# Issuing four weight chunks from ScalarE's DMA queue beside SyncE's in a two-layer macaron transformer

## The chip, the cores and the metric

One Trainium2 chip, eight cores, the same program on each. The time is the device time in microseconds (us) of the slowest core for one execution; several executions were timed and their median is given.

## What is computed

The input is 16 sequences of 256 rows of 128 numbers, in 32-bit floats. Every stage normalizes its rows and adds its result to them:

```
x = x + 0.5 * ffn0(layernorm(x))     # 8 experts, top 2 by sigmoid score, which scales the input; h = relu(up)^2
x = x + attn0(layernorm(x))          # 16 heads, rotary part, one null key, causal
x = x + 0.5 * ffn0(layernorm(x))
x = x + 0.5 * ffn1(layernorm(x))     # 8 experts, top 2 by softmax, h = relu(up + b1)
x = x + attn1(layernorm(x))          # 16 heads, bias by relative position, causal
x = x + 0.5 * ffn1(layernorm(x))
```

`ffn0` has 8 experts of 256 hidden columns, `ffn1` 8 of 512. Both are used twice with the same weights.

## The kernel before

Each core takes two sequences, called streams 0 and 1, through all six stages (`STAGES`, line 29). The two streams are independent, and their steps are interleaved so that one stream's arithmetic fills the other's waits. The order on each engine is written out by hand: every engine has generators for its parts of the work (one for each stream, some for splitting weights and preparing constants), and `in_turn` (lines 113 to 118) advances the generator whose number stands next in the engine's string in `TURNS` (lines 89 to 110). For ScalarE the string begins `002222020220200000`: 0 is stream 0, 2 is the splitting of the first layer's weights (`split_hi`). For VectorE it begins `004003333333330333`: 0 is stream 0, 3 is `split_lo` of the first layer, 4 the constants. All five engines are in order, and they meet through semaphores alone.

Matmuls get 32-bit accuracy from pairs of rounded parts: each matrix is split into a high part, rounded by ScalarE (`split_hi`, line 1011), and a low part, the difference, taken in two halves by VectorE for the first layer (`split_lo`, lines 1018 and 1020). The weights of a layer arrive in eight chunks, alternately up and down (`chunks`, lines 997 to 1001): chunk n is an up chunk for even n, a down chunk for odd n. A chunk of the first layer is 128 partitions by 512 numbers, 256 KB; of the second layer 512 KB. Each chunk has its own semaphore `f.loaded[n]`, on which `split_hi` waits.

All transfers are issued by SyncE (SP), in this order (lines 1036 to 1046): the rows of x of stream 0 (line 1038); `first`, the constants needed at once (identity, gate weights and others, line 1039); the eight chunks of the first layer (line 1005); the rows of stream 1 (line 1041); six later constants (line 1043); eleven for the attentions (line 1045); the eight chunks of the second layer (line 1005). Then SP waits until VectorE has prepared the curves of the position bias, and stores them to DRAM four times (line 1050); before the first attention's rotary step VectorE (line 787) and GpSimd (line 704) wait until those stores have landed.

The first stage of stream 0 begins thus. VectorE takes the statistics of the rows (line 141) and subtracts the mean (line 152). TensorE transposes them with the identity from `first` (line 173), ScalarE copies the result to SBUF as xT (line 180), TensorE multiplies by the gate weights (line 273), ScalarE takes the exponential (line 321), and VectorE does the routing (lines 427 to 449). In ScalarE's order the first four chunks are cast after the exponential; in VectorE's order the low halves follow the routing. TensorE's first up matmul (line 232) waits for the low part of the first up chunk. The functions that the diff touches:

Of the kernel before, what the change touches and what calls it, by code (L numbers as in the profile page):

```python
# [21 lines left out]
P = 128  # L22
# [90 lines left out]
def in_turn(engine, parts):  # L113

    for p in parts:
        next(p)
    for turn in TURNS[engine]:
        next(parts[int(turn)], None)
# [58 lines left out]
def norm_act(nc, act, s, n):  # L177
    yield
    act.wait_ge(s.xT_psum, n + 1)
    nc.scalar.copy(s.norm.xT[:, :], s.ps[:, 0, 0:T]).then_inc(s.xT_ready, 1)  # L180
# [11 lines left out]
def first_step(f, c):  # L192

    return c * f.nj if f.layer == 0 else 2 * f.other_nj + (c - 2) * f.nj


def by_vector(f, j):

    return j % LO_EVERY[f.layer] == 0 or j == f.nj - 1
# [8 lines left out]
def lo_ready(eng, s, f, c, j):  # L208
    vector = by_vector(f, j)
    earlier = 0 if f.layer == 0 else f.other_lo[vector]  # L210
    eng.wait_ge(s.lo_vector if vector else s.lo_pool, earlier + lo_steps(f, c, j, vector))
# [91 lines left out]
def ffn_act(nc, act, s, g, f, n, c):  # L303
    m, J0 = s.ffn, first_step(f, c)

    def copy_weights(two):
        act.wait_ge(s.wb_full, c * E // 2 + two + 1)
        if two >= 2:

            act.wait_ge(s.scaled_full, J0 + (two - 1) * f.nb)  # L310
        nc.scalar.copy(m.wb[:, two % 2, :], s.ps[:, 2, :]).then_inc(s.wb_copied, 1)  # L311

    yield from norm_act(nc, act, s, n)
    yield
    if f.layer == 0:
        act.wait_ge(s.gate_psum, c + 1)

        act.wait_ge(s.rstd_ready, n + 1)
        for t in range(ST):
            here = slice(t * E, (t + 1) * E)  # L320
            i = nc.scalar.activation(m.gexp[:, here], s.ps[:, 1, here], ACT.Exp, scale=s.norm.rstd[:, t:t + 1])
        i.then_inc(s.gate_exp, 1)
    else:
        act.wait_ge(s.gate_in, c - 1)
        nc.scalar.activation(m.gexp[:, :], m.gsub[:, :], ACT.Exp).then_inc(s.gate_exp, 1)
    yield
    act.wait_ge(s.wT_psum, c + 1)
    nc.scalar.copy(m.wT[0:WR, :], s.ps[0:WR, 1, T:2 * T]).then_inc(s.wT_ready, 1)
    yield
    copy_weights(0)  # L330
    for j in range(f.nj):
        yield
        if j % f.nb == 0 and j + f.nb < f.nj:
            copy_weights(j // f.nb + 1)
            yield
        act.wait_ge(s.scaled_full, J0 + j + 1)
        if j >= NH:
            act.wait_ge(s.down_done, J0 + j - NH + 1)
        rounded = ACT.Square if f.layer == 0 else ACT.Relu
        nc.scalar.activation(m.h_hi[:, j % NH, :], m.scaled[:, j % NS, :], rounded).then_inc(s.hi_full, 1)  # L340
        if f.layer == 0 or not by_vector(f, j):
            if j >= NH:
                yield
                lo_ready(act, s, f, c, j - NH)
            nc.scalar.activation(m.h[:, j % NH, :], m.scaled[:, j % NS, :], rounded).then_inc(s.h_full, 1)  # L345
    yield
    if f.b2 is not None:
        act.wait_ge(s.y_full, c - 1)
    act.wait_ge(s.down_done, J0 + f.nj)
    nc.scalar.copy(m.yT[:, :], s.ps[:, 3, 0:T]).then_inc(s.yT_ready, 1)  # L350
# [503 lines left out]
def whole(t):  # L854
    return {2: lambda: t[:, :], 3: lambda: t[:, :, :], 4: lambda: t[:, :, :, :]}[len(t.shape)]()
# [6 lines left out]
def instances():  # L862

    seen = {"ffn": 0, "attn": 0}
    for n, kind in enumerate(STAGES):
        yield n, kind, seen[kind[:-1]]
        seen[kind[:-1]] += 1


def program(nc, a, out):  # L870

    ctx = ExitStack()
    with ctx:
# [27 lines left out]
        def ffn_layer(layer, nb, other_nb, stack, **own):  # L901
            name = f"ffn{layer}"
            up, down = (split_matrices(f"{name}_{x}", E * nb, stack) for x in ("up", "down"))
            return group(layer=layer, nb=nb, nj=E * nb // 2, other_nj=E * other_nb // 2, up=up, up_hi=up[1], up_lo=up[2],
                         down=down, down_hi=down[1], down_lo=down[2], hi_done=sem(f"{name}_hi"), lo_done=sem(f"{name}_lo"),
                         loaded=[sem(f"load_{name}_{n}") for n in range(2 * E * nb // (2 * nb))], chunk=2 * nb, **own)
# [7 lines left out]
        with ExitStack() as brief:  # L914
            f0 = ffn_layer(0, 2, 4, brief, gate=view["gate0"], b1=None, b2=None, scale=0.5, expert_bias=view["expert_bias"])
# [81 lines left out]
        def chunks(f):  # L997

            for n in range(2 * E * f.nb // f.chunk):
                blocks = slice(n // 2 * f.chunk, (n // 2 + 1) * f.chunk)  # L1000
                yield f"{('up', 'down')[n % 2]}{f.layer}", n, blocks, [x[:, blocks, :] for x in (f.up, f.down)[n % 2]]

        def load_chunks(eng, f):
            for name, n, blocks, (raw, _, _) in chunks(f):
                eng.dma_start(raw, a[name].rearrange("p (n m) -> p n m", m=P)[:, blocks, :]).then_inc(f.loaded[n], 16)  # L1005

        def split_hi(act, f):
            for _, n, _, (raw, hi, _) in chunks(f):
                yield
                act.wait_ge(f.loaded[n], 16)  # L1010
                nc.scalar.copy(hi, raw).then_inc(f.hi_done, 1)
# [10 lines left out]
        def of_stream(s, eng, ffn, attn, before):  # L1022

            for n, kind, c in instances():
                f = layers[kind]
                stage = (attn if kind.startswith("attn") else ffn)(s, f, n, c)
                next(stage)
                yield
                if kind in before:
                    eng.wait_ge(*before[kind])  # L1030
                yield from stage
# [3 lines left out]
        @block.sync  # L1035
        def _(sp):
            rows = a["x"].rearrange("(s t p) d -> s p t d", p=P, t=ST)
            sp.dma_start(streams[0].x[:, :, :], rows[0]).then_inc(streams[0].loaded, 16)
            sp.dma_start(first[:, :], a["first"]).then_inc(load_const, 16)
            load_chunks(sp, f0)  # L1040
            sp.dma_start(streams[1].x[:, :, :], rows[1]).then_inc(streams[1].loaded, 16)
            for dst, name in later_constants:
                sp.dma_start(whole(dst), a[name]).then_inc(load_later, 16)
            for dst, name in for_attention:
                sp.dma_start(whole(dst), a[name]).then_inc(load_attn, 16)
            load_chunks(sp, f1)

            sp.wait_ge(curve_step, 3)
            for n in range(4):
                sp.dma_start(curves_dram[:, n, :, :], curves[:, n:n + 1, :].broadcast_to([H, COPIES, T])).then_inc(curves_stored, 16)  # L1050
            sp.wait_ge(curves_stored, 64)

            for s in streams:
                sp.wait_ge(s.x_done, 3)
            for table, curve in ((table_k, 0), (table_q, 2)):
                for kind in range(2):
                    for at in range(0, P, COPIES):
                        shifted = bass.AP(curves_dram, (curve + kind) * COPIES * T + P - 1 - at, [[T - 1, COPIES], [4 * COPIES * T, H], [1, P]])
                        sp.dma_start(table[at:at + COPIES, :, kind * P:(kind + 1) * P], shifted).then_inc(load_tables, 16)
            out_rows = out.rearrange("(s t p) d -> s p t d", p=P, t=ST)  # L1060
            for s in streams:
                sp.wait_ge(s.x_done, len(STAGES))
                sp.dma_start(out_rows[s.number], s.x[:, :, :]).then_inc(stored, 16)
            sp.wait_ge(stored, 16 * STREAMS)
# [54 lines left out]

        @block.scalar  # L1120
        def _(act):
            in_turn("scalar", [of_stream(s, act, lambda s, f, n, c: ffn_act(nc, act, s, g, f, n, c),
                               lambda s, f, n, b: attn_act(nc, act, s, g, f, n, b), {}) for s in streams]
                    + [split_hi(act, f0), split_hi(act, f1)])
# [94 lines left out]
```

## Time and profile before

| | |
|---|---|
| median of 3 timed runs | 298.94 us (298.25 to 300.78) |
| the profiled execution, its own time | 300.01 us |
| its span on the slowest core (core 3), first to last instruction | 298.3 us |
| spans of all cores | 294.0 to 298.3 us |
| TensorE matmuls busy | 260.2 us, 87% of the span |
| VectorE, ScalarE, GpSimd busy | 217.7, 195.8, 146.0 us |
| read from HBM by one core | 12.36 MB |

The profiled execution took 1.7 us beyond its span. Times in the rows are microseconds from the start of the span, unless a row's heading says otherwise. PE is TensorE, PEld its weight load, DVE VectorE, ACT ScalarE, POOL GpSimd, SPq the queue of SyncE's DMA issues; L1005 is line 1005. In a timeline a row gives start, length, what was done, and in brackets how long the engine had been idle and what ended that. Names of tiles stand without numbers, so `ffn_up_raw` is the up chunks of either layer.

### The profile page before, as it was taken

The page shows a single profiled execution, that of the slowest core. Times are in us where ns is not written, and L with a number is a line of the kernel's source. Part 1 is how long each engine was busy: PE and PEld are TensorE (multiplying, and loading weights), DVE is VectorE, ACT ScalarE, POOL GpSimd, SP SyncE. Part 2 cuts the span into 40 slices and gives each one's busy share as a digit, 9 for nine tenths or more (in the row PEclk, how much of TensorE's full clock was granted, in tenths as well). Part 3 has the DMA queues.
Part 4 walks back from the last instruction along what each step waited for, and adds up shares of the span by engine and source line. Part 5 has one row for each costly group of instructions (what it writes and reads, how often), then busy time and mean ns, then how long its engine had stood idle before and what let it go on. Part 6 is the DMA issues. An engine that isn't in the chain of part 4 may idle for free.

```text
span 298.3 us, 5924 instructions; the slowest of 8 cores (294.0 to 298.3 us)
## 1 busy us (share of the span) xinstructions
PE 260.2 (87%) x1992; PEld 224.7 (75%) x1992; DVE 217.7 (73%) x776; ACT 195.8 (66%) x397; POOL 146.0 (49%) x186
## 2 busy tenths in 40 slices
PE   2399697898887789899999999879899699999995
PEld 1299596486554588799999999638566488999995
DVE  3799976499715579768889678867975549888672
ACT  2588887756566286768678677237658537689572
POOL 1033178724899142333657885253405306556752
PEclk9999998555588699989999999955555559999999
DMA  6989970000000000000899960000000000000000
GB/s 60 262 204 250 331 131 5 1 1 2 1 2 0 2 0 1 2 0 3 114 126 128 127 74 2 0 0 3 0 0 3 1 0 2 1 2 1 2 19 20
DMA packets 15711, 14.06 MB, mean 47 GB/s; under 512 B 1520, under 2 KB 13632, under 8 KB 15680
## 3 DMA queue, kind: packets, MB, share of 16 engines
q1 hardware_dynamic: 15680, 13.68, 25.9%
q8 instruction: 16, 0.26, 0.4%
q14 instruction: 15, 0.12, 0.1%
HBM read 12.36 MB, written 1.31 MB: 46 GB/s over the span
## 4 chain that ended last, share of the span: by engine, by line
PE 58%; DVE 10%; SPq 9%; POOL 9%; DMA 6%; ACT 4%; issue 3%; DVEq 0%; POOLq 0%; ACTq 0%
PE s_banks L232 6%; PE s_banks L262 6%; DMA curves_dram<-s_curves 6%; PE s_banks L256 6%; PE s_banks L234 5%; PE s_banks L233 5%; PE s_banks L257 5%; PE s_banks L529 5%; SPq L1005 5%; PE s_banks L585 3%; PE s_banks L536 2%; POOL s_probs L694 2%; PE s_banks L547 2%; DVE s_junk L760 2%; PE s_banks L557 2%
## 5 line engine op out<-in xcount | busy, mean ns | idle before, releaser
L363 POOL TENSOR_TENSOR s_h_lo<-s_h,s_h_hi 128x512 fp32r<-128x512 f32 x56 | 75.8, 1362 | 81.2 <-ACT s_h L345 77.7
L340 ACT ACTIVATE s_h_hi<-s_scaled 128x512 fp32r<-128x512 f32 x96 | 59.7, 630 | 21.3 <-DVE s_scaled L391 12.7
L391 DVE SCALAR_TENSOR_TENSOR s_scaled<-s_banks,b,s_wb 128x256 f32<-128x256 f32 x128 | 54.1, 476 | 12.1 <-PE s_banks L234 11.3
L232 PE MATMUL s_banks<-s_x_hi,ffn_up_hi 128*128 128x256 f32 x192 | 58.4, 304 | 5.1 <-DVE ffn_up_lo L1020 4.3
L233 PE MATMUL s_banks<-s_x_lo,ffn_up_hi 128*128 128x256 f32 x192 | 55.7, 290 | 0.0
L234 PE MATMUL s_banks<-s_x_hi,ffn_up_lo 128*128 128x256 f32 x192 | 55.5, 289 | 0.0
L256 PE MATMUL s_banks<-s_h_hi,ffn_down_hi 128*128 128x256 f32 x192 | 51.0, 288 | 0.0
L257 PE MATMUL s_banks<-s_h_hi,ffn_down_lo 128*128 128x256 f32 x192 | 49.9, 282 | 0.0
L345 ACT ACTIVATE s_h<-s_scaled 128x512 f32<-128x512 f32 x76 | 47.3, 622 | 0.0
L232 PEld LDWEIGHTS s_banks<-s_x_hi,ffn_up_hi 128*128 128x128 f32 x192 | 38.2, 199 | 7.2 <-issue 5.1
L262 PE MATMUL s_banks<-s_h_lo,ffn_down_hi 128*128 128x256 f32 x192 | 39.0, 286 | 1.7 <-DVE s_h_lo L401 1.7
L233 PEld LDWEIGHTS s_banks<-s_x_lo,ffn_up_hi 128*128 128x128 f32 x192 | 38.4, 200 | 0.1
L234 PEld LDWEIGHTS s_banks<-s_x_hi,ffn_up_lo 128*128 128x128 f32 x192 | 38.2, 199 | 0.0
L256 PEld LDWEIGHTS s_banks<-s_h_hi,ffn_down_hi 128*128 128x128 f32 x192 | 36.4, 190 | 0.4
L257 PEld LDWEIGHTS s_banks<-s_h_hi,ffn_down_lo 128*128 128x128 f32 x192 | 36.5, 190 | 0.1
L262 PEld LDWEIGHTS s_banks<-s_h_lo,ffn_down_hi 128*128 128x128 f32 x192 | 29.5, 190 | 2.4 <-DVE s_h_lo L401 2.2
L386 DVE SCALAR_TENSOR_TENSOR s_scaled<-s_banks,s_wb 128x512 f32<-128x512 f32 x32 | 21.5, 684 | 5.8 <-PE s_banks L234 4.1
L529 PE MATMUL s_banks<-s_probs,s_v 128*32 128x256 f32 (+1 forms) x256 | 22.6, 498 | 2.4 <-POOL s_probs L694 2.2
L311 ACT COPY s_wb<-s_banks 128x512 f32<-128x512 f32 x32 | 18.6, 582 | 8.0 <-PE s_banks L242 7.7
L760 DVE CUSTOM_DVE_ANT_0 s_junk<-s_banks,mask 128x128 bf16<-128x128 f32 x64 | 18.6, 353 | 4.6 <-PE s_banks L558 4.6
L585 PE MATMUL s_banks<-s_q2T,s_kT 26*128 26x256 f32 x64 | 19.5, 521 | 2.2 <-ACT s_oT L616 1.9
L674 ACT ACTIVATE s_probs<-s_biased_scores 128x384 f32<-128x384 f32 x32 | 15.9, 522 | 6.4 <-DVE s_biased_scores L834 4.0
(159 smaller groups left out, 517.1 us busy)
## 6 DMA issues: line engine op xcount, KB each, us to landing
ffn_up_raw<-in_up SPq DMA_DIRECT2D x4, 512.0 KB, 11.8
ffn_down_raw<-in_down SPq DMA_DIRECT2D x4, 512.0 KB, 12.4
table_k<-curves_dram SPq DMA_DIRECT2D x16, 128.0 KB, 7.7
table_q<-curves_dram SPq DMA_DIRECT2D x16, 128.0 KB, 9.6
ffn_up_raw<-in_up SPq DMA_DIRECT2D x4, 256.0 KB, 8.3
ffn_down_raw<-in_down SPq DMA_DIRECT2D x4, 256.0 KB, 8.5
curves_dram<-s_curves SPq DMA_DIRECT2D x4, 256.0 KB, 14.2
wqkv<-in_wqkv SPq DMA_DIRECT2D x2, 192.0 KB, 3.4
```

What stands on the lines that cost most here:

```text
L232: mm(u, f.up_hi[:, k, :], m.x_hi[:, :], start=True, stop=False)
L233: mm(u, f.up_hi[:, k, :], m.x_lo[:, :], start=False, stop=False)
L234: last = mm(u, f.up_lo[:, k, :], m.x_hi[:, :], start=False, stop=True)
L256: mm(y, f.down_hi[:, k, :], h, start=k == 0, stop=False)
L257: mm(y, f.down_lo[:, k, :], h, start=False, stop=False)
L262: q = mm(y, f.down_hi[:, k, :], h, start=False, stop=last and i == 1 and f.b2 is None)
L340: nc.scalar.activation(m.h_hi[:, j % NH, :], m.scaled[:, j % NS, :], rounded).then_inc(s.hi_full, 1)
L345: nc.scalar.activation(m.h[:, j % NH, :], m.scaled[:, j % NS, :], rounded).then_inc(s.h_full, 1)
L363: nc.gpsimd.tensor_tensor(m.h_lo[:, j % NH, :], m.h[:, j % NH, :], m.h_hi[:, j % NH, :].bitcast(fp32), ALU.subtract).then_inc(s.lo_pool, 1)
L391: i = v.scalar_tensor_tensor(out=m.scaled[:, j % NS, k * T:(k + 1) * T], in0=s.ps[:, j % NU, k * T:(k + 1) * T], scalar=f.b1[:, 2 * j + k: ...
L529: i = mm(o, w.v[:, t, h, :], w.probs[:, h // 2 % NPR, h % 2, lo:hi], start=t == 0, stop=t == 1)
L585: mm(o[:, 0:T], w.kT[rows, j, 0:P], w.q2T[rows, j, 0:T], start=True, stop=True)
```

## The change

`load_chunks` gets a parameter that says which chunks it issues. SyncE issues the four down chunks of the first layer at the place where it issued all eight, and ScalarE issues the four up chunks on its own DMA queue, ahead of all its other work. The semaphores, sizes, destinations and the order of the steps on every engine stay.

```
-        def load_chunks(eng, f):
+        def load_chunks(eng, f, parities=(0, 1)):
             for name, n, blocks, (raw, _, _) in chunks(f):
-                eng.dma_start(raw, a[name].rearrange("p (n m) -> p n m", m=P)[:, blocks, :]).then_inc(f.loaded[n], 16)
+                if n % 2 in parities:
+                    eng.dma_start(raw, a[name].rearrange("p (n m) -> p n m", m=P)[:, blocks, :]).then_inc(f.loaded[n], 16)
...
             sp.dma_start(first[:, :], a["first"]).then_inc(load_const, 16)
-            load_chunks(sp, f0)
+            load_chunks(sp, f0, parities=(1,))
...
         @block.scalar
         def _(act):
+            load_chunks(act, f0, parities=(0,))
             in_turn("scalar", [of_stream(s, act, lambda s, f, n, c: ffn_act(nc, act, s, g, f, n, c),
```

## Rows read from the trace of the kernel before

**Rows 1.** The page, 40 slices of the span and the chain that ended last.

```profile
PEclk9999998555588699989999999955555559999999
DMA  6989970000000000000899960000000000000000
...
PE 58%; DVE 10%; SPq 9%; POOL 9%; DMA 6%; ACT 4%; issue 3%; DVEq 0%; POOLq 0%; ACTq 0%
```

**Rows 2.** Waits of core 3, 0 to 60 us; sum, times, longest.

```profile
PEld s_banks L173 <- DMA first<-in_first: 4.9, 1, 4.9
...
DVE s_bn L141 <- DMA s_x<-in_x: 3.5, 1, 3.5
...
ACT ffn_up_hi L1011 <- DMA ffn_up_raw<-in_up: 2.3, 1, 2.3
...
DVE s_geo_cos L787 <- DMA curves_dram<-s_curves: 0.3, 1, 0.3
```

**Rows 3.** Timeline of VectorE, core 3, 0 to 46.5 us.

```profile
4.29 0.50 DVE L152 TENSOR_SCALAR s_xn<-s_x,s_mv 128x128 f32<-128x128 f32 x2
...
10.19 0.24 DVE L449 TENSOR_TENSOR s_wparts<-s_w,s_wparts 128x80 fp32r<-128x80 f32 x1
10.53 0.42 DVE L1018 TENSOR_TENSOR ffn_up_lo<-ffn_up_raw,ffn_up_hi 128x256 fp32r<-128x256 f32 x1
...
45.90 0.43 DVE L787 TENSOR_TENSOR s_geo_cos<-s_qkv,cos 128x256 f32<-128x256 f32 x1 [0.26 <-DMA curves_dram<-s_curves]
```

**Rows 4.** DMA issues, core 3; count, KB, us to landing.

```profile
first<-in_first SPq DMA_DIRECT2D x1, 110.0 KB, 3.2
```

**Rows 5.** Timeline of SP's queue, core 3, 0 to 9.3 us.

```profile
0.81 0.42 SPq L1038 DMA_DIRECT2D s_x<-in_x  x1
1.28 0.46 SPq L1039 DMA_DIRECT2D first<-in_first  x1
1.79 0.42 SPq L1005 DMA_DIRECT2D ffn_up_raw<-in_up  x1
...
3.67 1.52 SPq L1005 DMA_DIRECT2D ffn_up_raw<-in_up  x1
5.23 2.42 SPq L1005 DMA_DIRECT2D ffn_down_raw<-in_down  x1
```

**Rows 6.** Timeline of ScalarE, core 3, 0 to 12 us.

```profile
0.81 1.28 ACT L180 ACT_TABLE_LOAD   x1 [0.81 <-PEq L1211]
5.64 0.37 ACT L180 COPY s_xT<-s_banks 128x256 f32<-128x256 f32 x1 [3.55 <-PE s_banks L173]
...
9.88 0.62 ACT L1011 CAST ffn_up_hi<-ffn_up_raw 128x512 fp32r<-128x512 f32 x1 [2.27 <-DMA ffn_up_raw<-in_up]
```

**Rows 7.** Timeline of core 4, 7 to 10.4 us.

```profile
7.33 0.61 ACT L1011 CAST ffn_up_hi<-ffn_up_raw 128x512 fp32r<-128x512 f32 x1
...
10.17 0.42 DVE L1018 TENSOR_TENSOR ffn_up_lo<-ffn_up_raw,ffn_up_hi 128x256 fp32r<-128x256 f32 x1
```

**Rows 8.** Core 3 by stretches: busy us by engine, clock, DMA share, GB/s.

```profile
1.80:3.60 1.80, 0.00 (x0) 0.00 (x0) 0.11 (x1) 0.29 (x1) 0.00 (x0) 1.00 0.80 116
3.60:8.00 4.40, 1.66 (x6) 1.22 (x6) 2.45 (x13) 0.80 (x3) 0.95 (x2) 1.00 0.79 61
8.00:12.00 4.00, 0.57 (x3) 0.60 (x4) 3.66 (x15) 1.96 (x4) 0.00 (x0) 1.00 0.97 323
```

**Rows 9.** Timeline of VectorE, core 6, 3 to 11 us.

```profile
5.36 0.17 DVE L1110 TENSOR_SCALAR first<-first 128x8 f32<-128x8 f32 x1 [1.00 <-DMA first<-in_first]
...
10.65 0.24 DVE L449 TENSOR_TENSOR s_wparts<-s_w,s_wparts 128x80 fp32r<-128x80 f32 x1
```

**Rows 10.** Spans and mean granted clock by core.

```profile
core 0: 294.0 us, clock 0.861
...
core 3: 298.3 us, clock 0.840
...
core 6: 295.7 us, clock 0.856
```

## The prediction, made before the change was run

> **What bounds the kernel now.** I read the page first, then the waits of the first 60 us, then the engines one by one up to 12 us, because the change touches only how eight chunks of weights are issued there. The page [rows 1] shows TensorE on 58% of the chain that ended last, and the DMA engines busy only in slices 0 to 5 and 19 to 23: what the change can do to the DMA directly is done by 45 us. Among the waits of the first 60 us [rows 2], only four transfers release an engine: the rows of x, the constants `first`, the first up chunk, and the curves, for 0.3 us. No other chunk and no other constant is waited for on this core.
>
> The start is a single file. VectorE gets the rows at 3.5 [rows 2] and has them centred at 4.29 + 0.50 = 4.79 [rows 3]; TensorE's transposes also need the identity in `first`, which lands 3.2 us after its issue at 1.28, so at 4.48 [rows 4, 5]. From there: ScalarE's copy of xT at 5.64 [rows 6], the gate, its exponential, and VectorE's routing arithmetic until 10.19 + 0.24 = 10.43 [rows 3]. ScalarE meanwhile waits 2.27 us for the first up chunk and casts it from 9.88 to 10.50 [rows 6]; VectorE starts the low half at 10.53 [rows 3], and TensorE's first up matmul waits for that. So two things arrive together: the routing at 10.43 and the cast at 10.50. ScalarE's wait looks large, but only some 0.10 us of it (10.43 to 10.53) is VectorE's wait as well.
>
> Core 4 of the same execution has already made the experiment: there the chunk was cast at 7.33 with no wait, 2.5 us sooner than on core 3, and VectorE still began its low half only at 10.17, with no idle time ahead of it: it came straight from its routing [rows 7]. An early up chunk alone buys nothing more than this.
>
> **The change, part by part.**
>
> *SP's queue loses four issues.* Undisturbed an issue takes 0.43 us and one begins every 0.47; the fifth and sixth weight chunk took 1.52 and 2.42 [rows 5]. At least 4 x 0.47 = 1.9 us go, and more where stalls go with them. What follows on SP (down chunks, x of stream 1, constants, second-layer weights, curves) is issued earlier. Its worth is what somebody waits for: nothing in rows 2 but the curves, 0.26 us on VectorE [rows 3]. Bytes are the same and the DMA engines have a share of 0.97 from 8 to 12 us [rows 8], so the curves may not come sooner at all; but the wait also goes if the main file is later. I take 0.26 as gone in either case.
>
> *ScalarE gains four issues ahead of its work.* By SP's own rows 4 x 0.47 = 1.9 us. They stand before the table load (0.81 to 2.09), which then ends near 0.81 + 1.9 + 1.28 = 4.0. The copy of xT, its first work, is at 5.64 [rows 6]: 1.6 us of cover, and the cost is nothing. Without the cover: if two of the four stall as SP's fifth and sixth chunks did, by (1.52 - 0.43) + (2.42 - 0.43) = 3.1 us, the table is loaded at 7.1 and the copy is 1.5 us late; if ScalarE is held until SP's sixth chunk was through (7.65), the copy follows at 8.9, 3.3 us late. Behind ScalarE's copy stand the gate matmul, the routing and all else. SP issued x, `first` and four chunks without a stall, so four on a queue of their own most likely don't stall.
>
> *Up chunks come alongside x and `first`.* This is the term that counts. Today these two, 128 + 110 = 238 KB, move ahead of the weights, from 1.8 to 3.6 us at 116 GB/s [rows 8]. Then the weights crawl at 61 GB/s from 3.6 to 8.0 with the DMA engines at a share of 0.79: they are occupied, but each packet is slow. Only from 8 us do 323 GB/s flow. After the change, ScalarE issues the first up chunk at the same instant as SP issues x, so packets of a slow first touch share the engines with the two transfers on which the single file hangs. The trace of before has no two load queues side by side, so this is bounded. Below: no interference, 0. Above: each byte of x and `first` is accompanied by one of an up chunk that moves at 61 GB/s, 238 / 61 = 3.9 us. If the accompanying bytes move at 323, it is 0.7; at the 116 GB/s of these two transfers themselves, 238 / 116 = 2.05. I take 2.05, the rate of the nearest stretch. `first` then lands at 4.48 + 2.05 = 6.53, and x, with 128 of the 238 KB, 1.1 us late, so the centred rows are at 5.9 and `first` decides: 6.53 - 4.79 = 1.74 us of delay at the transposes. That a late `first` costs is seen on core 6: there VectorE idled 1.00 us for it, and its routing ended at 10.65 + 0.24 = 10.89, 0.46 later than on core 3 [rows 9].
>
> On this the Trainium skill bears ("DMA: Bandwidth & Descriptors", section "Issuing engines are not separate DMA queues"): transfers begun on different engines run on the same 16 DMA engines and interleave, and a second issuer saves only sequencer time. By that rule the gain is 1.9 us of issues for which nobody waits, and the interleaving leads to the forecast's side, not to the 298.6 of the first rival; no row of the kernel before, with its one load queue, shows it.
>
> *What goes and what is late next.* ScalarE's wait for the first up chunk goes (0.10 us of worth). Routing then ends about 12.2, all casts of the first chunks lie before it, and the same file runs on, shifted. The delay is not absorbed later: from 8 to 12 us VectorE is busy 3.66 of 4.00 [rows 8], and all engines follow written orders. At 45.9 us the curves' 0.26 us absorbs its part.
>
> **Sum.** +1.74 - 0.10 - 0.26 = +1.38 us. The profiled execution took 300.01 us (span 298.3 and 1.7 around it), so 301.4 for it; it lies 1.07 above the median of 298.94, and I count from the median: 300.3.
>
> **Rivals.**
>
> *No interference (not slower).* x and `first` are small and early. If their packets get through ahead of the up chunk, the file starts as now and only gains remain: 298.94 - 0.10 - 0.26 = 298.6. For it: x and `first` went at nearly twice the 61 GB/s of the first weights. Against: after the change the first up chunk is issued with x at 0.81 and no longer at 1.79 [rows 5], so that head start is lost.
>
> *Packet for packet (slower).* Place: the DMA engines from 1.9 us; price: 3.9 - 0.31 (slack of `first` before 4.79) - 0.36 = +3.2, so 302.2. It decides if up packets are as slow at 2 us as they were from 3.6 to 8 and x and `first` take turns with them. For it: the slowness looks like one of first touch, since 4.4 x 61 = 268 KB, about one chunk, pass before the rate rises. The Trainium skill ("DMA: Bandwidth & Descriptors", section "Queues, rings and completion order") says that a DMA engine goes round its queue rows by packets, and that a completion count lands only after all earlier writes of that DMA engine, whichever queue they came from; that would be this rival.
>
> *ScalarE's issues stall.* If the two queues share what held SP at its fifth chunk, ScalarE is held as worked out: 3.3 - 0.36 = +2.9, so 301.9; on top of the packet delay it would reach 304.
>
> *The change doesn't do what it says.* If the table load stays first on ScalarE, the up chunks are issued from 2.1 on, later than x and `first` and 0.3 later than today's 1.79; they don't disturb, and nothing is gained: 298.9.
>
> Beside these stands the TensorE clock [rows 10]: core 0 is 4.3 us shorter than core 3 at a mean clock of 0.861 against 0.840, and core 6, late at the start, is 2.6 us shorter at 0.856. The slices in which the clock is at its lower level [rows 1] may move with a shift at the start, by a us or so in either direction.
>
> **Chances.** Forecast (a delay of 0.7 to 2.9 us) 0.50; no interference 0.20; change without effect 0.05; packet for packet 0.15; stalls 0.10. Each of the last two lies about at the limit of 1%, 301.9 (about what a measurement of this kernel tells from no change): I count all of the packet case and most of the stalls as beyond it, 0.24 slower. Faster by over 1% needs 3 us that no wait here offers; 0.03 for a kinder clock. Same: 0.73. The range runs from 298.0, no interference and the best of the shown runs' spread, to 303.6, stalls with part of the packet delay; the likeliest case's own is 299.6 to 301.5.
>
> **What would show it.** Right: VectorE's first statistics after 4 us, the transposes near 6.6, the routing's end near 12.2, no wait of ScalarE for the up chunk, no wait for curves. ScalarE's four issues at 0.43 us each with the table load ending near 4.0. Wrong: the routing still ending near 10.4 (no interference), or after 13.5 (packet for packet); an issue on ScalarE of over 1 us (stalls); the table load at 0.81 (no effect). If the routing is late and the time is not, the claim that nothing later absorbs it fails.

## The result, and the profile after

The change made the kernel slower: 303.75 us against 299.01 in the same comparison, a ratio of 1.0162 with a 95% interval of 1.0103 to 1.0221. That is 0.15 us beyond the range that was given (298.0 to 303.6), and on the side of the rival that was called packet for packet. The profiled execution took 303.6 us, with a span of 301.8 on its slowest core, core 2.

The page of the kernel after, its lines for the 40 slices and for the chain that ended last:

```profile
PEclk9999999775555589999999999977555559999999
DMA  6999920000000000000399990000000000000000
GB/s 125 318 211 349 189 34 2 0 2 2 0 3 0 0 2 1 2 0 1 68 129 128 131 107 1 2 0 1 2 0 3 1 0 2 1 2 1 2 17 20
...
PE 63%; DVE 16%; ACT 7%; POOL 6%; issue 4%; DMA 3%; DVEq 0%; POOLq 0%; ACTq 0%
```

SP's queue, 9% of the chain before [rows 1], is gone from it, and DMA has 3%. One transfer holds all of it: the rows of x. Waits of core 2 in the first 60 us (sum, times, longest):

```profile
PEld s_banks L173 <- DMA first<-in_first: 10.1, 1, 10.1
DVE s_bn L141 <- DMA s_x<-in_x: 8.7, 1, 8.7
ACT s_xT L180 <- PE s_banks L173: 6.5, 1, 6.5
```

Two of the four transfers of [rows 2] are no longer waited for, the first up chunk and the curves. The other two are waited for much longer: VectorE gets the rows at 8.7 where it got them at 3.5 (in the mean of the eight cores at 7.04 and 3.30). Timeline of VectorE, core 2:

```profile
8.67 0.49 DVE L141 BATCH_NORM_STATS2 s_bn<-s_x 128x6 f32<-128x128 f32 x2 [8.67 <-DMA s_x<-in_x]
9.48 0.48 DVE L152 TENSOR_SCALAR s_xn<-s_x,s_mv 128x128 f32<-128x128 f32 x2
...
15.36 0.24 DVE L449 TENSOR_TENSOR s_wparts<-s_w,s_wparts 128x80 fp32r<-128x80 f32 x1
15.52 0.42 DVE L1019 TENSOR_TENSOR ffn_up_lo<-ffn_up_raw,ffn_up_hi 128x256 fp32r<-128x256 f32 x1
...
50.77 0.47 DVE L787 TENSOR_TENSOR s_geo_cos<-s_qkv,cos 128x256 f32<-128x256 f32 x1
```

Beside [rows 3] every row is about 5 us later, from the subtraction of the mean (4.29 to 9.48) to the first rotary step (45.90 to 50.77): the single file runs as before and starts late. Timeline of ScalarE and of its DMA issues (ACTq), core 2:

```profile
0.81 2.19 ACTq L1006 DMA_DIRECT2D ffn_up_raw<-in_up  x4
3.03 1.28 ACT L180 ACT_TABLE_LOAD   x1 [3.03 <-issue]
10.81 0.37 ACT L180 COPY s_xT<-s_banks 128x256 f32<-128x256 f32 x1 [6.49 <-PE s_banks L173]
...
12.67 0.62 ACT L1012 CAST ffn_up_hi<-ffn_up_raw 128x512 fp32r<-128x512 f32 x1
```

The four issues take 2.19 us, the table is loaded at 4.3, and ScalarE then idles 6.49 us for TensorE's transposes. So its issues cost nothing here. The first cast follows the exponential without a wait, against 2.27 us of waiting in [rows 6].

The copy of xT is the best single mark of the start, as each core has one. Over cores 0 to 7 it began at 5.48, 5.64, 5.79, 5.64, 5.47, 5.62, 6.10, 5.40 before (mean 5.64) and at 10.04, 9.17, 10.81, 8.29, 9.61, 9.15, 9.72, 10.28 after (mean 9.63): **+3.99 us**. VectorE's first low half is 3.94 us later in the mean (10.40 to 14.34), the first rotary step 4.09 (45.99 to 50.08), the end of the span 3.2 (296.1 to 299.3). The mean granted clock of the eight cores is 0.850 before and 0.854 after, so the clock is not the cause.

How much passes while x is waited for? Stretches from the span's start to x's landing (busy us by engine, clock, DMA share, GB/s), before on core 3, then after on cores 2 and 7:

```profile
0.00:3.49 3.49, 0.00 (x0) 0.00 (x0) 0.00 (x1) 1.28 (x1) 0.20 (x4) 1.00 0.41 58
```

```profile
0.00:8.67 8.67, 0.00 (x0) 0.00 (x0) 0.00 (x0) 1.28 (x1) 0.20 (x4) 1.00 0.72 155
...
0.00:6.04 6.04, 0.00 (x0) 0.00 (x0) 0.01 (x1) 1.28 (x1) 0.20 (x4) 1.00 0.52 95
```

The last number times the first is what had begun to move: 3.49 x 58 = 202 KB before, 8.67 x 155 = 1,344 KB and 6.04 x 95 = 574 KB after. x is 131 KB and `first` 113 (KB of 1,000 bytes). Before, x comes with some of `first` and nothing else. After, even if all of `first` is taken off, 330 KB of weights on core 7 and 1,100 on core 2 have begun to move before VectorE starts on x; in the mean of the eight cores, reckoned in the same way, 678. And in bytes they don't crawl: as nothing moves until about 1.8 us, core 7's 574 KB went at 574 / 4.24 = 135 GB/s and core 2's at 1,344 / 6.87 = 196, above the 116 of [rows 8]. The DMA engines do other work first.

The traces also hold a record of each single piece that a DMA engine moved: its queue, size, start and length. A piece of x is one row of 512 bytes, a piece of a weight chunk 2 KB. By these records the last piece of x ended at 6.49 us in the mean of the eight cores, against 2.62 before. Until then 472 KB of ScalarE's queue had begun (315 to 672 over the cores), and 81 KB of SP's own later chunks; the rest of the 678 began in the 0.55 us between that end and VectorE's start. This gap was 0.68 us before, so the delay lies in the moving and not in the report of the end.

### The profile page after: what moved, and what is told of

The parts are those of the page before. It is cut to its first block, busy times and chain, and to the rows that moved or that the text cites. A ratio compares the mean times of both kernels' runs of the same rounds, so it can differ in the third digit from the quotient of the medians.

```text
span 301.8 us, 5924 instructions; the slowest of 8 cores (297.2 to 301.8 us)
## 1 busy us (share of the span) xinstructions
PE 261.5 (87%) x1992; PEld 224.3 (74%) x1992; DVE 216.7 (72%) x776; ACT 195.3 (65%) x397; POOL 146.5 (49%) x186
## 4 chain that ended last, share of the span: by engine, by line
PE 63%; DVE 16%; ACT 7%; POOL 6%; issue 4%; DMA 3%; DVEq 0%; POOLq 0%; ACTq 0%
PE s_banks L529 7%; PE s_banks L232 6%; PE s_banks L262 6%; PE s_banks L233 6%; PE s_banks L234 6%; PE s_banks L256 5%; PE s_banks L257 5%; PE s_banks L585 4%; DMA s_x<-in_x 3%; PE s_banks L536 2%; DVE s_junk L760 2%; PE s_banks L242 2%; POOL s_h_lo L363 2%; PE s_banks L547 2%; PE s_banks L557 2%
## 5 line engine op out<-in xcount | busy, mean ns | idle before, releaser
L529 PE MATMUL s_banks<-s_probs,s_v 128*32 128x256 f32 (+1 forms) x256 | 23.9, 528 | 0.1
L585 PE MATMUL s_banks<-s_q2T,s_kT 26*128 26x256 f32 x64 | 20.6, 564 | 3.0 <-ACT s_oT L616 2.7
## 6 DMA issues: line engine op xcount, KB each, us to landing
table_q<-curves_dram SPq DMA_DIRECT2D x16, 128.0 KB, 10.4
```

The lines of the kernel that those rows point to most:

```text
L529: i = mm(o, w.v[:, t, h, :], w.probs[:, h // 2 % NPR, h % 2, lo:hi], start=t == 0, stop=t == 1)
L585: mm(o[:, 0:T], w.kT[rows, j, 0:P], w.q2T[rows, j, 0:T], start=True, stop=True)
```

## The experiments

In the table, "copy of xT" is the mean start over the eight cores, and its difference from the 5.64 of the kernel before; the ratio is to the kernel before on the same chip.

| run | copy of xT, us | ratio, 95% interval |
|---|---|---|
| the change | 9.63 (+4.0) | 1.0162 [1.0103, 1.0221] |
| e1_act_after_landing | 9.14 (+3.5) | 1.0122 [1.0072, 1.0173] |
| e2_one_up_chunk | 8.90 (+3.3) | 1.0143 [1.0091, 1.0195] |
| e3_two_up_chunks | 9.71 (+4.1) | 1.0154 [1.0082, 1.0227] |
| e4_swapped | 9.14 (+3.5) | 1.0149 [1.0101, 1.0196] |
| e5_sp_waits | 5.52 (-0.1) | 1.0064 [1.0032, 1.0096] |
| e6_first_on_act | 6.17 (+0.5) | 1.0036 [1.0005, 1.0066] |
| e7_late_act | 5.93 (+0.3) | 1.0062 [1.0022, 1.0101] |
| e8_x_beside | 6.72 (+1.1) | 1.0050 [1.0016, 1.0085] |
| e9_four_small | 5.60 (0.0) | 0.9987 [0.9944, 1.0030] |
| e10_weights_contiguous | 6.85 (+1.2) | 1.0020 [0.9976, 1.0064] |
| f1_change_contiguous | 7.67 (+2.0) | 1.0060 [1.0021, 1.0098] |
| f2_before_contiguous | 5.72 (+0.1) | 0.9979 [0.9941, 1.0017] |

Read down the two columns: 3 to 4 us at the start go with 1.2 to 1.6% (3.6 to 4.8 us), 1 to 2 us with 0.2 to 0.6%. The time follows the start, about one for one, but for two runs that lose 0.6% with a start that is as before: in e5_sp_waits the weights come late, and e7_late_act is taken up below.

**The same issues, after x and `first` have landed** (against the change):

```
         @block.scalar
         def _(act):
+            act.wait_ge(streams[0].loaded, 16)
+            act.wait_ge(load_const, 16)
             load_chunks(act, f0, parities=(0,))
```

> ScalarE still issues the four up chunks, but only once x of stream 0 and the constants have landed. Theory (turns: the packets of x and of the constants take turns on the DMA engines with up packets that are slow at first touch): x and the constants land as in the kernel before, VectorE's first statistics at 3 to 4 us, copy of xT at 5.4 to 6.2; the up chunks, issued near 5, land late, so that the first cast comes at 9.5 to 12; time 299 to 301.5. Rival (issuing these four from ScalarE costs wherever it stands, by the second queue itself or by what follows later): 303 to 304 as with the change.

x was undisturbed: VectorE's first statistics began at 2.9 to 3.4 on all cores. Yet the copy of xT came at 8.65 to 9.63. Timeline of ScalarE, core 6:

```profile
5.55 2.32 ACTq L1006 DMA_DIRECT2D ffn_up_raw<-in_up  x4
7.90 1.28 ACT L180 ACT_TABLE_LOAD   x1 [7.90 <-issue]
9.19 0.37 ACT L180 COPY s_xT<-s_banks 128x256 f32<-128x256 f32 x1
```

The copy follows the table load with no idle time: wait, four issues and table load stand ahead of it in ScalarE's order. The experiment restored x and broke something else, and its time missed. What it does show is that ScalarE's issues cost once the cover is gone (here wait and issues together make the copy 3.5 us late), and that a late copy costs about as much in time whatever makes it late.

**One up chunk, and two, on ScalarE's queue** (against the change; the others go back to SP):

```
-        def load_chunks(eng, f, parities=(0, 1)):
+        def load_chunks(eng, f, parities=range(8)):
...
-                if n % 2 in parities:
+                if n in parities:
...
-            load_chunks(sp, f0, parities=(1,))
+            load_chunks(sp, f0, parities=(1, 2, 3, 4, 5, 6, 7))
...
             load_chunks(act, f0, parities=(0,))
```

For two chunks the lists are `(1, 3, 4, 5, 6, 7)` and `(0, 2)`.

> Only the first up chunk is issued by ScalarE, the other seven chunks by SP in the old order. Turns: 8 slow packets on each DMA engine beside the 16 of x and the 8 of the constants; most of the slowness is in that first chunk, so most of the delay stays: copy of xT at 7.5 to 9, time 301 to 303. Rival (each issue or each byte on the second queue costs the same): a quarter of the 4.7 us, copy of xT near 6.6, time near 300.2.

> The first two up chunks are issued by ScalarE, six by SP. Turns: 16 packets beside the 24 of x and the constants: copy of xT at 8 to 10, time 302 to 303.7. Rival (the same cost for each issue): half, copy of xT near 7.6, time near 301.4.

One chunk gives 3.3 of the 4.0 us, two give all of it (one profiled execution each; over the cores the copy began at 7.80 to 10.07 and at 9.18 to 10.29). ScalarE of the run with one chunk, core 4, then the stretch to x's landing on its core 0:

```profile
0.80 0.45 ACTq L1006 DMA_DIRECT2D ffn_up_raw<-in_up  x1
1.28 1.28 ACT L180 ACT_TABLE_LOAD   x1 [1.28 <-PEq L1213]
10.07 0.37 ACT L180 COPY s_xT<-s_banks 128x256 f32<-128x256 f32 x1 [7.51 <-PE s_banks L173]
```

```profile
0.00:7.31 7.31, 0.00 (x0) 0.00 (x0) 0.00 (x1) 1.28 (x1) 0.20 (x4) 1.00 0.68 153
```

With one issue of 0.45 us and the table loaded at 2.6, ScalarE is out of the question as a cause. The second row says more: 7.31 x 153 = 1,118 KB had begun to move when VectorE started on x. Ahead of x and beside it stood only x, `first` (113 KB) and the one chunk (262 KB), 506 KB together. So over 600 KB were pieces that SP had issued *behind* x and `first`, on the same queue. By the records of the pieces, 418 KB of them had begun when the last piece of x ended, at 6.73 us (274 in the mean of the eight cores, 31 to 459). This fits 16 DMA engines that don't keep step: some are far into the next chunks while the slowest still has a piece of x to fetch, and x is complete only with that one. The records don't name the engine, so this is a reading and not shown. What they do show is single pieces of the up chunk that took very long: on this core the median is 84 ns, the mean 262 and the longest 1,707. So the price is not set by the bytes beside x alone; it goes with pieces that hold an engine for long.

**Roles exchanged** (against the change; ScalarE issues x and `first`, SP the eight chunks in order):

```
-            sp.dma_start(streams[0].x[:, :, :], rows[0]).then_inc(streams[0].loaded, 16)
-            sp.dma_start(first[:, :], a["first"]).then_inc(load_const, 16)
-            load_chunks(sp, f0, parities=(1,))
+            load_chunks(sp, f0)
...
-            load_chunks(act, f0, parities=(0,))
+            rows = a["x"].rearrange("(s t p) d -> s p t d", p=P, t=ST)
+            act.dma_start(streams[0].x[:, :, :], rows[0]).then_inc(streams[0].loaded, 16)
+            act.dma_start(first[:, :], a["first"]).then_inc(load_const, 16)
```

> The other way round: ScalarE issues x of stream 0 and the constants, SP all eight chunks from its start. Turns: it doesn't matter which queue carries which, x and the constants share with the first chunks just as well: copy of xT at 8 to 11, time 302 to 305. Rival (ScalarE's queue is served first, or SP's packets are held by it): x and the constants land as before or sooner, copy of xT at 5 to 6, time 298 to 299.5.

+3.5 us and 1.0149: as bad. It doesn't matter which engine issues what; the weights beside x matter, and neither a rank of the queues nor ScalarE as such.

**SP waits for x and `first` before the first chunk** (against the kernel before, all on SP):

```
             sp.dma_start(first[:, :], a["first"]).then_inc(load_const, 16)
+            sp.wait_ge(streams[0].loaded, 16)
+            sp.wait_ge(load_const, 16)
             load_chunks(sp, f0)
```

> The kernel before, but SP waits for x of stream 0 and the constants to land before it issues the first chunk (near 4.5). Theory A (the weights are slow when they are first touched, about one chunk of each half): the slow stretch follows the start of the weights, from about 6 to 10; the first up chunk is cast near 12.5, time 300.5 to 302. Theory B (everything is slow until about 8 us after the start, whatever is read): the first up chunk comes at 8.5 to 10, time as before, 299 to 300.5. Either way x and the constants show where they land with nothing beside them: statistics at 2.9 to 3.5, constants by 4.5 on every core, no wait of VectorE for them.

The start was undisturbed (statistics at 2.94 to 3.09, copy at 5.07 to 5.98). The first up chunk was cast on core 1 at 11.99 after a wait, and on core 4 at 6.94 without one:

```profile
11.99 0.62 ACT L1011 CAST ffn_up_hi<-ffn_up_raw 128x512 fp32r<-128x512 f32 x1 [4.07 <-DMA ffn_up_raw<-in_up]
...
6.94 0.62 ACT L1011 CAST ffn_up_hi<-ffn_up_raw 128x512 fp32r<-128x512 f32 x1
```

The result is mixed: the slow stretch of [rows 8] follows the weights to their later time on some cores and is absent on others, in one execution. So it is not tied to the first microseconds of the program alone. The late weights are felt further on: the first rotary step came at 47.97 in the mean, 2.0 us later than before.

**Only the constants on ScalarE; two late chunks on ScalarE; four small constants on ScalarE** (against the change, with the chunks back on SP; of the late ones SP issues the other six):

```
-            sp.dma_start(first[:, :], a["first"]).then_inc(load_const, 16)
...
+            act.dma_start(first[:, :], a["first"]).then_inc(load_const, 16)
```

```
         def split_hi(act, f):
...
+                if f is f0 and n == 0:
+                    load_chunks(act, f0, only=(4, 6))
```

```
-            for dst, name in later_constants:
+            for dst, name in later_constants[4:]:
...
+            for dst, name in later_constants[:4]:
+                act.dma_start(whole(dst), a[name]).then_inc(load_later, 16)
```

> The kernel before, with the constants alone issued by ScalarE at its start and all else by SP. Turns: the constants share with x, whose packets are quick, and then with the first up chunk, which starts 0.47 us sooner than before; they land at 3.5 to 6, time 298.5 to 301. Rival (any use of the second queue costs what the change cost): 303 to 305.

> ScalarE issues only the third and fourth up chunk, and only after the exponential of the gate, when x and the constants have long landed and its table is loaded; SP issues the other six. Turns: x and the constants land as before, copy of xT at 5.4 to 6.2, time as before within 0.5%, 298.5 to 301.4. Rival (any use of the second queue costs what the change cost): 303 to 305.

> The kernel before, with four small constants (together under 61 KB) issued by ScalarE at its start and no weight chunk. Theory (ScalarE's four issues ahead of its work are covered, and little data beside x costs little): table load ends near 4 to 4.5, copy of xT at 5.4 to 6.6, time 298.8 to 301. Rival (the four issues on ScalarE or the second queue itself make the loss): 303 to 305.

The constants beside x cost 0.5 us at the copy, and four small constants nothing. Two up chunks issued behind the exponential (at 7.57 and 8.04 on core 1, whose copy was at 6.01) can't touch the copy: their 0.3 us is how far this mark scatters from one execution to the next, and a strided chunk on a second queue is harmless to x once x is there. ScalarE of the last, core 2:

```profile
2.27 0.45 ACTq L1123 DMA_DIRECT2D gate<-in_gate  x1
2.76 1.28 ACT L180 ACT_TABLE_LOAD   x1 [2.76 <-issue]
5.81 0.37 ACT L180 COPY s_xT<-s_banks 128x256 f32<-128x256 f32 x1 [1.77 <-PE s_banks L173]
```

Four issues ahead of the table load, the load itself at 2.76, and still 1.77 us of idle time: issues on ScalarE are covered, as the prediction had it, when nothing large runs with them. Where the 0.6% of the late chunks arises was not followed up; their expectation of no change is missed by that much.

**What lies beside x: its own tensor, or weights without a stride.** With all chunks on SP again, ScalarE loads 256 KB more at the start, into a tile that nobody reads: one contiguous block of the input, or the first 32 rows of the up weights, which are contiguous too. SP's last wait counts the extra transfer.

```
+            act.dma_start(spare[:, :], a["x"].rearrange("(p t) d -> p (t d)", p=P)).then_inc(stored, 16)
```

```
+            act.dma_start(spare[:, :], a["up0"].rearrange("p (c f) -> (p c) f", f=4 * D)[0:P, :]).then_inc(stored, 16)
```

> The kernel before with one transfer more: ScalarE loads 256 KB at its start, the same size and packets as an up chunk, but from the rows of x (contiguous), into a buffer nobody reads. Theory A (what costs is that weight packets are slow at first touch): quick packets beside x cost little, copy of xT at 5.5 to 7, time 299 to 301. Rival (any 256 KB on the other queue cost x the same): copy of xT at 7.8 to 10, time 303 to 305, as with one up chunk.

> One 256 KB transfer more at ScalarE's start, into a buffer nobody reads, now from the up weights but contiguous (all of rows 0 to 31, instead of a quarter of each of 128 rows); 2 KB packets as before. If what makes the up packets slow is the tensor (its bytes untouched until then): as with one up chunk, copy of xT at 7.8 to 10, time 303 to 305. If it is the chunk's stride of 8 KB: as with the contiguous rows of x, copy of xT at 6 to 7.3, time 299.5 to 301.5.

+1.1 and +1.2 us, where the one up chunk of the same size cost +3.3. ScalarE with the contiguous rows of weights, core 6:

```profile
0.80 0.45 ACTq L1123 DMA_DIRECT2D spare<-in_up  x1
...
6.96 0.37 ACT L180 COPY s_xT<-s_banks 128x256 f32<-128x256 f32 x1 [4.40 <-PE s_banks L173]
```

So the size alone doesn't make the price, nor does the tensor. What sets the up chunk apart is its pattern: a chunk takes 2 KB from each of 128 rows that lie 8 KB apart. The records of the pieces show it: beside x the 2 KB pieces of the one up chunk took 197 ns in the mean of the eight cores (the longest on a core 504 to 1,953), those of the contiguous rows of weights 87 (124 to 579).

**First touch.** SP first loads an up chunk (or a down chunk) into a spare tile and waits for it; then follows the order of the run with one up chunk.

```
+            sp.dma_start(spare[:, :], a["up0"][:, 0:4 * D]).then_inc(stored, 16)
+            sp.wait_ge(stored, 16)
             sp.dma_start(streams[0].x[:, :, :], rows[0]).then_inc(streams[0].loaded, 16)
...
+            act.wait_ge(stored, 16)
             load_chunks(act, f0, parities=(0,))
```

> SP loads the first up chunk into a spare buffer and waits for it; only then x, the constants and seven chunks follow on SP while ScalarE issues the first up chunk once more, as in the run with one up chunk. All is late by that wait (5 to 9 us). What is read is x from its issue on SP to VectorE's statistics: 2.1 to 2.9 us in the kernel before, 4.9 to 7.1 with one up chunk beside it. If slowness is of the first touch of those bytes: 2.5 to 4 us. If it is of that chunk's pattern whenever it is read: 5 to 7 us. If it is of the first 8 us of the execution: 2.5 to 4.

> As the run before it in this call, but the transfer waited for is the first down chunk, so that the up chunk beside x is untouched. First touch of those bytes: x takes 5 to 7 us from its issue. Pattern: 5 to 7. The first 8 us of the execution alone: 2.5 to 4. So both quick means the start, this one slow and the other quick means first touch, both slow means the pattern.

Of these two only the traces are read, not the times. SP with the up chunk loaded first, core 3, and VectorE of the same core:

```profile
0.81 0.39 SPq L1040 DMA_DIRECT2D spare<-in_up  x1
3.91 0.38 SPq L1042 DMA_DIRECT2D s_x<-in_x  x1
...
8.82 0.49 DVE L141 BATCH_NORM_STATS2 s_bn<-s_x 128x6 f32<-128x128 f32 x2 [8.82 <-DMA s_x<-in_x]
```

The strided chunk, alone, had landed 3.1 us after its issue, and the very same 256 KB were then read again beside x. x still took 8.82 - 3.91 = 4.9 us here and up to 6.9 on other cores (4.5 to 7.4 with the down chunk), against 2.7 undisturbed. So neither the first touch of these addresses nor the first microseconds make the weights slow. Alone the pattern isn't slow either, with all eight cores loading at once; it is when other transfers run with it. The same pieces took 86 to 115 ns in the mean of a core when alone, and 117 to 238 when read again beside x.

**The change, and the kernel before, with contiguous chunks.** The weights of the first layer lie in DRAM chunk by chunk, each a block of 256 KB:

```
-                eng.dma_start(raw, a[name].rearrange("p (n m) -> p n m", m=P)[:, blocks, :]).then_inc(f.loaded[n], 16)
+                rows = a[name] if f.layer else a[name][n // 2 * P:(n // 2 + 1) * P, :]
+                src = rows.rearrange("p (n m) -> p n m", m=P)
+                eng.dma_start(raw, src[:, blocks, :] if f.layer else src).then_inc(f.loaded[n], 16)
...
+    def by_chunk(v):
+        return c(v.reshape(P, 4, 4 * P).transpose(1, 0, 2)).reshape(4 * P, 4 * P)
```

> The change as it is, but each chunk of the first layer lies in DRAM as one block of 256 KB (rows of 2 KB back to back) instead of a quarter of each of 128 rows of 8 KB. If the up packets are slow beside x because of the stride: they take some 90 ns as alone; x has 16 turns of them per DMA engine, 16 x 87 ns = 1.4 us, the constants 8 more, 0.7; copy of xT at 6.5 to 8, time 300 to 302. If the stride doesn't matter and any weights beside x are slow at times: copy of xT at 8.3 to 10.8 and 303 to 305, as with the change.

> The kernel before with the same layout of the chunks. Stride: the weights no longer crawl from 3.6 to 8 us; first up chunk landed by 6 to 7.5, its cast without a wait, routing's end unchanged near 10.4 (or up to 0.4 sooner where the constants were late), time 298 to 299.8, ratio 0.995 to 1.000. Rival (stride doesn't matter): GB/s from 3.6 to 8 stays at 60 to 150, ScalarE waits 1.3 to 2.3 us for the first up chunk as before, time as before.

The change on contiguous chunks, ScalarE on core 3, and on core 6 the stretch to x's landing:

```profile
2.71 1.28 ACT L180 ACT_TABLE_LOAD   x1 [2.71 <-issue]
7.20 0.37 ACT L180 COPY s_xT<-s_banks 128x256 f32<-128x256 f32 x1 [3.21 <-PE s_banks L173]
```

```profile
0.00:4.44 4.44, 0.00 (x0) 0.00 (x0) 0.00 (x1) 1.28 (x1) 0.20 (x4) 1.00 0.60 147
```

Half of the delay goes (+2.0 for +4.0), and the ratio falls to 1.006. x itself is only 1.5 us late (first statistics at 4.77 in the mean); now `first` comes last, and VectorE waits 0.2 to 1.5 us for it on all eight cores. By x's landing 4.44 x 147 = 653 KB had begun to move, at 653 / 2.64 = 247 GB/s. The kernel before on the same layout, stretch from 3.6 to 8.0 on core 3, its ScalarE on core 5, and VectorE on core 2:

```profile
3.60:8.00 4.40, 1.68 (x6) 1.22 (x6) 2.06 (x10) 1.26 (x4) 0.88 (x2) 1.00 0.68 224
```

```profile
7.37 0.42 ACT L321 ACTIVATE s_gexp<-s_banks,s_rstd 128x8 f32<-128x8 f32 x2 [1.18 <-PE s_banks L273]
7.69 0.62 ACT L1013 CAST ffn_up_hi<-ffn_up_raw 128x512 fp32r<-128x512 f32 x1
...
10.10 0.24 DVE L449 TENSOR_TENSOR s_wparts<-s_w,s_wparts 128x80 fp32r<-128x80 f32 x1
```

224 GB/s where [rows 8] has 61. Core 3 was one of three slow ones there: over the eight cores the stretch had 56 to 142 GB/s before and has 224 to 273 here. No core waits for its first up chunk any more (first casts at 7.34 to 7.89). The time is the same, 0.9979 [0.9941, 1.0017], as the routing still ends near 10.3. This run has the up chunks early without touching x, and that is worth nothing that can be measured.

## Why the prediction missed

**The term that counts was mis-sized.** The prediction says: "Below: no interference, 0. Above: each byte of x and `first` is accompanied by one of an up chunk that moves at 61 GB/s ... I take 2.05, the rate of the nearest stretch." That made 1.74 us at the transposes; measured are 3.99 at the copy behind them. The rate was somewhat low: 135 to 196 GB/s, not 116. The share was far too low: ahead of the end of x, which is 131 KB, not as many bytes of weights but 472 KB of ScalarE's queue and 81 of SP's own, in the mean. x had been put at 1.1 us late and was 3.74 late at the first statistics. The rejected upper end of 3.9 us (and the rival's +3.2) is near the measured size, but by its 61 GB/s, which no core showed, and not by its share.

What should have stood there is the size of the pieces. The rows of x are 512 bytes, those of `first` 880, the pieces of a weight chunk 2 KB. An estimate by one piece in turn from each queue gives 131 x 4 = 524 KB of weights beside x; measured are the 472, with a scatter from 315 to 672 that the estimate doesn't explain. At 524 KB and the 135 to 196 GB/s of the two cores x would have been put at 2.7 to 3.9 us late, measured 3.74. This is worked out after the event, with the rates of the run itself.

The Trainium skill ("DMA: Bandwidth & Descriptors", section "Queues, rings and completion order") says that a DMA engine goes round its queue rows by whole packets. The prediction read that rule as a rival with equal bytes, which it gives only where the packets are of equal size. The mean agrees with turns by single pieces; how many pieces make up a packet in the page's sense no run here shows. That one chunk costs nearly what four do doesn't follow from turns alone: with the single pieces of the strided chunk taking up to 2.2 us, their length counts as well as their number. A contiguous chunk fits the bytes better: 262 KB at the 247 GB/s of f1_change_contiguous would be 1.1 us, measured +1.2.

**Half of the price or more is the pattern of the weights.** Shown by laying them out by chunk (+2.0 for +4.0) and by a contiguous 256 KB beside x (+1.2 for +3.3). The prediction had the slow stretch in its rows and took it for a slowness of first touch, which the two runs with a chunk loaded beforehand rule out. The Trainium skill (the same page, section "Latency and other measured facts") gives lower rates for rows at a pitch of large powers of two, 207 GB/s at 512 KiB and 103 at 4 MiB, and advises contiguous tiles. No run here has such a pitch. At the 8 KB pitch of this kernel, far below those, the direction is the same: 61 against 224 GB/s on core 3 between 3.6 and 8.0 us. Why the pattern is slow only in company was not settled; no run here looks into the memory.

**`first` was to decide, x "1.1 us late".** On most cores x was last by itself: on core 2 it came 5.2 us later than on core 3 before, and the transposes followed its centring. Cores 1, 5 and 7 also waited for `first` (1.07, 0.76 and 2.21 us of VectorE's time). As the term that comes last, `first` is right only with contiguous chunks, in f1_change_contiguous.

**What held.** The single file: a late start goes through unchanged, +3.9 at the first low half and +4.1 at 46 us, and the runs' times follow it. The worth of an early up chunk: 0.10 us was said, and f2_before_contiguous shows none. The issues: four on ScalarE were put at 1.9 us, took 2.19 on core 2, and were covered. The fourth took 1.42, 1.17 and 1.18 us on cores 1, 5 and 7, which is the sign named for stalls, but all four together took at most 2.87 and stayed within the cover. Without cover, in e1_act_after_landing, the copy was 3.5 us late; that this is near the 3.3 worked out for a ScalarE that is held is luck, as there the wait for x and `first` held it. The waits for the first up chunk and the curves went. The signs named beforehand as "wrong" told it: the routing ended at 15.6 on core 2, beyond the 13.5 given for packet for packet, and later than 13.5 on every core but core 3 (13.08).

**The remainder.** The sum is now +3.99 at the start, about -0.2 for the curves (the 0.26 and 1.29 us that cores 3 and 7 waited for them, over eight cores), and 0 for the chunk: 3.8, against 4.74 between the medians, whose interval (1.03% to 2.21%, so 3.1 to 6.6 us) holds it.

## What to carry to other kernels

A second DMA queue was no second road here: one 256 KB chunk on it made the start 3.3 us late. Don't put bulk on it while a small transfer is on its way for which the whole kernel waits. Price sharing by pieces and by how long single ones take, not by bytes: here a transfer of 131 KB in rows of 512 bytes waited while 472 KB in pieces of 2 KB began. And lay weights out in DRAM so that each chunk is one block; here that halved the harm to its neighbour.

## What was not expected of the hardware

- One 256 KB transfer beside x delays the start by 3.3 us, two by 4.1, four by 4.0: the price saturates at once.
- With one up chunk beside x, 418 KB from behind x on its own queue had begun on core 0 before the last piece of x ended (274 KB in the mean of the cores).
- Single 2 KB pieces of a strided chunk took up to 2.2 us beside x (core 6 of the change), where the median is 84 ns.
- The strided chunk landed 3.1 us after its issue when alone, and took 8.7 us in the median of the four of the change on core 2:

```profile
ffn_up_raw<-in_up ACTq DMA_DIRECT2D x4, 256.0 KB, 8.7
```
